# The second mixture's weights are split into halves in another stage, by other engines

**Profile.** One profiled execution on the slowest core, in us unless ns is written; L12 is line 12 of the kernel. 1 busy time (PEld: TensorE's weight loads), 2 busy tenths in 40 slices (PEclk: granted clock), 3 DMA queues, 4 the chain that ended last, 5 costly groups with the idle time before them and its releaser, 6 DMA issues. The chain is left out here.

```text
span 2155.7 us, 52223 instructions
## 1 busy us (share of the span) xinstructions
PE 1733.1 (80%) x16077; PEld 1198.8 (56%) x16077; DVE 1551.9 (72%) x4519; ACT 1427.1 (66%) x3231; POOL 1456.7 (68%) x1570
## 2 busy tenths in 40 slices
PE   6999999799999367777646887777774499999974
PEld 3555555588877245555432444444443377777753
DVE  5888888578887456666545888888885388888854
ACT  5777777488888355556406988888884377777750
POOL 3555656368888647767762788888887267766765
PEclk9999999699999689999957988999986699999985
DMA  6100000211111256666461112111101577777738
GB/s 117 24 0 0 0 0 1 89 57 46 46 45 49 85 154 184 175 177 179 136 247 26 44 56 85 59 56 48 53 30 40 175 230 226 233 232 227 235 115 358
DMA packets 169841, 233.73 MB, mean 108 GB/s; under 512 B 60032, under 2 KB 131957, under 8 KB 162190
## 3 DMA queue, kind: packets, MB, share of 16 engines
q1 hardware_dynamic: 142446, 172.32, 26.4%
q0 software_dynamic: 26880, 52.27, 7.3%
q10 hardware_dynamic: 288, 6.42, 0.7%
HBM read 155.37 MB, written 79.23 MB: 109 GB/s over the span
## 5 line engine op out<-in xcount | busy, mean ns | idle before, releaser
L2591 POOL DMA_INDIRECT expert_out<-moe_yr,moe_to x448 | 494.1, 1103 | 261.2 <-DVE moe_yr L2570 140.0
L1148 POOL DMA_INDIRECT expert_rows<-d_row,d_pos x392 | 384.0, 980 | 117.7 <-issue 94.2
L2506 ACT ACTIVATE moe_ah<-moe_hps,moe_w 128x512 f32<-128x512 f32 (+1 forms) x336 | 230.1, 685 | 201.5 <-PE moe_hps L2456 197.6
L2547 DVE TENSOR_TENSOR moe_hl<-moe_ah,moe_hh 128x512 fp32r<-128x512 f32 (+1 forms) x336 | 235.8, 702 | 98.0 <-ACT moe_hh L2511 92.1
L550 POOL TENSOR_TENSOR window_pr<-window_pr,window_rc 113x392 f32<-113x392 f32 x128 | 108.9, 851 | 107.2 <-DVE window_rc L494 107.2
L1366 PE MATMUL scales_ptps<-ident,scales_pr 113*128 113x113 f32 x512 | 102.4, 304 | 94.8 <-DVE scales_sc L1464 62.5
L2454 PE MATMUL moe_hps<-moe_xh,moe_w 128*128 128x512 f32 (+1 forms) x336 | 138.5, 412 | 33.4 <-DMA moe_w<-moe_split 28.5
L1366 PEld LDWEIGHTS scales_ptps<-ident,scales_pr 113*128 113x128 f32 x512 | 64.6, 156 | 146.9 <-DVE scales_sc L1464 65.4
L2466 PE MATMUL moe_yps<-moe_hh,moe_w 128*128 128x512 f32 (+1 forms) x336 | 144.3, 430 | 0.9 <-DVE moe_hl L2547 0.9
L2442 PE MATMUL moe_xps<-ident,moe_xb 128*128 128x128 f32 x448 | 73.7, 290 | 87.0 <-DMA moe_xb<-expert_rows 86.9
L538 POOL TENSOR_TENSOR window_sc<-window_sc,window_mx 113x392 f32<-113x392 f32 x128 | 107.8, 842 | 50.8 <-DVE window_mx L468 49.9
(11 more groups left out here) (282 smaller groups left out, 5096.4 us busy)
## 6 DMA issues: line engine op xcount, KB each, us to landing
moe_w<-moe_split SPq DMA_DIRECT2D x56, 1026.5 KB
moe_xb<-expert_rows SPq DMA_DIRECT2D x112, 264.0 KB, 3.2
moe_w<-moe_split SPq DMA_DIRECT2D x56, 449.5 KB
c_yy<-expert_out SPq DMA_DIRECT2D x28, 448.0 KB
final_yy<-expert_out SPq DMA_DIRECT2D x28, 448.0 KB
expert_out<-moe_yr,moe_to POOLq DMA_INDIRECT x448
X<-in_x SPq DMA_DIRECT2D x32, 196.0 KB, 2.8
expert_rows<-d_row,d_pos POOLq DMA_INDIRECT x392
```

The costliest lines, as they stand in the source:

```text
L1148: pool.indirect_dma_start(out=self.rows_dram, out_offset=bass.IndirectOffsetOnAxis(ap=self.pos[j][:, i, k:k + 1], axis=0), in_=self.row[j] ...
L2506: act.activation(ah[n % NH][0:P, :], hps[n % 3][0:P, :], func, bias=bias(b, k)[0:P]).then_inc(h_done, 1)
L2547: dve.tensor_tensor(hl[n % NH][0:P, :], ah[n % NH][0:P, :], hh[n % NH][0:P, :].bitcast(F32), ALU.subtract).then_inc(hl_done, 1)
L2591: pool.indirect_dma_start(out=y_dram, out_offset=bass.IndirectOffsetOnAxis(ap=to[j][:, t:t + 1], axis=0), in_=yr[j][:, t, :], in_offset=No ...
```

**Old kernel.**

| | us |
|---|---|
| median of 3 runs | 2164.03 |
| span of the profiled execution | 2155.7 |
| three-scale attention, stretch 1130 to 1590 | 460 |
| first mixture, stretch 760 to 1070 | 310 |
| busy in the span: PE / DVE / ACT / POOL | 1733.1 / 1551.9 / 1427.1 / 1456.7 |

**Reference program.**

```python
x = window_attention(x) + x               # 8 heads, relative bias
x = x + conv_attention(group_norm(x))     # 1 head of 128
t = to_tokens(x)
t = t + self_attention(layer_norm(t))
t = t + mixture2(layer_norm(t))           # 8 experts, top 2, hidden 192, exact gelu
t = t + three_scale_attention(layer_norm(t))   # keys of stride 1, 2 and 4
t = t + mixture3(layer_norm(t))           # 8 experts, top 2, hidden 512, tanh gelu
# a mixture: h = gelu(x @ W1[e] + b1[e]); y = h @ W2[e] + b2[e]; the two picks are weighted and summed
```

**Modification.** The attention stage no longer makes the halves of mixture 3. A new helper, `SplitAhead`, does it inside the blocks of mixture 2, with one buffer each for the raw weights and the two halves: at blocks 3, 9, 15, ... 45 SyncE loads an expert's weights behind the block's own loads, ScalarE makes the high half after that block's output, and VectorE (before: GpSimd) the low half; six blocks later SyncE stores both and then loads the next expert's. The biases go with block 0. The whole diff:

```diff
--- before.py
+++ after.py
@@ -780,7 +780,7 @@
 
 
 
-    def __init__(self, nc, sh, sb, sem, kind, e, wsplit, rows_dram, chunks, xt, small, joint=False, rings=3):
+    def __init__(self, nc, sh, sb, sem, kind, e, wsplit, rows_dram, chunks, xt, small, joint=False, rings=3, splits=True):
 
         self.NR = rings
 
@@ -797,8 +797,10 @@
         self.base8, self.tokens = sb("base8", [C, EXPERTS]), sb("tokens", [C, TILES])
         self.upto8, self.steps, self.blocks = sb("upto8", [C, EXPERTS * EXPERTS]), sb("steps", [C, STEPS]), sb("blocks", [C, NBLK])
         self.pad = sb("pad", [C, BLOCK // C, ROW])
-        self.raw = [sb(f"raw{i}", [C, e.half]) for i in range(2)]
-        self.wh, self.wl = [sb(f"wh{i}", [C, e.half], F32R) for i in range(2)], [sb(f"wl{i}", [C, e.half]) for i in range(2)]
+        self.splits = splits
+        if splits:
+            self.raw = [sb(f"raw{i}", [C, e.half]) for i in range(2)]
+            self.wh, self.wl = [sb(f"wh{i}", [C, e.half], F32R) for i in range(2)], [sb(f"wl{i}", [C, e.half]) for i in range(2)]
         self.st, self.mv = sb("dst", [C, QUAD, 6]), [sb(f"mv{i}", [C, QUAD, 2]) for i in range(2)]
         self.rs = [sb(f"drs{i}", [C, self.wide]) for i in range(2)]
         self.row = [sb(f"row{i}", [C, self.wide, ROW]) for i in range(self.NR)]
@@ -843,6 +845,8 @@
                          (self.upto8, "c_upto8"), (self.steps, "c_steps"), (self.blocks, "c_blocks")):
             sp.dma_start(dst[:, :], self.sh.inputs[src]).then_inc(self.loaded, 16)
         sp.dma_start(self.pad[:, :, :], self.sh.inputs["c_pad"]).then_inc(self.loaded, 16)
+        if not self.splits:
+            return
         sp.dma_start(wsplit[:, :, e.bias_at:e.width], self.bias_in).then_inc(self.b_stored, 16)
         for x in range(EXPERTS + 1):
             if x < EXPERTS:
@@ -862,9 +866,10 @@
         for x in range(EXPERTS):
             n = sp.value_load(self.offs[0:1, x:x + 1], min_val=0, max_val=EXPERTS * REGION - BLOCK)
             sp.dma_start(self.rows_dram[bass.ds(n, BLOCK)].rearrange("(t p) c -> p t c", p=C), self.pad[:, :, :]).then_inc(self.padded, 16)
-        for j in range(2):
-            sp.wait_ge(self.w_stored[j], 32 * EXPERTS // 2)
-        sp.wait_ge(self.b_stored, 16)
+        if self.splits:
+            for j in range(2):
+                sp.wait_ge(self.w_stored[j], 32 * EXPERTS // 2)
+            sp.wait_ge(self.b_stored, 16)
         sp.wait_ge(self.padded, 16 * (EXPERTS + 1))
 
 
@@ -1195,7 +1200,8 @@
         ko, sorted_ = ps("ko", [C, 512]), ps("sorted", [C, 512])
         vps = ps("vps", [C, GI, HP * HD])
         flat_vps = vps[:, :, :].rearrange("c b f -> c (b f)")
-        d = Dispatch(nc, sh, d_sb, sem, kind, e, wsplit, rows_dram, CHUNKS, [sorted_], sorted_[:, 3 * (C + EXPERTS):], joint=True)
+        d = Dispatch(nc, sh, d_sb, sem, kind, e, wsplit, rows_dram, CHUNKS, [sorted_], sorted_[:, 3 * (C + EXPERTS):], joint=True,
+                     splits=False)
         sps = ps("sps", [C, HEADS, 128])
         ptps = ps("ptps", [C, 512])
         ops_ = ps("ops", [C, 512])
@@ -1612,8 +1618,6 @@
                         lower(s)
                     if p == 2:
                         shares(s.ahead(-1))
-                    if p == 0 and due(s.g - 1) and s.g % 3 == 1 and s.g // 3 <= EXPERTS:
-                        d.split_low(pool, s.g // 3 - 1)
                     c = chunk(s, -5)
                     if c is not None and p < d.chunks[c][1]:
                         d.scatter(pool, c, (p,))
@@ -1768,8 +1772,6 @@
                         if c is not None:
                             d.names(act, c)
                             d.second(act, c)
-                        if due(s.g) and s.g % 3 == 0 and s.g // 3 <= EXPERTS:
-                            d.split_high(act, s.g // 3 - 1)
 
             steps(body)
 
@@ -2365,7 +2367,65 @@
                     d.split_high(act, s - 4)
 
 
-def blocks_phase(nc, sh, kind, e, func, wsplit, rows_dram, y_dram):
+class SplitAhead:
+
+
+
+
+
+    FIRST, EVERY = 3, 6
+
+    def __init__(self, sb, sem, e, wsplit, w_in, bias_in):
+        self.e, self.wsplit, self.w_in, self.bias_in = e, wsplit, w_in, bias_in
+        self.raw, self.wh, self.wl = sb("next_raw", [C, e.half]), sb("next_wh", [C, e.half], F32R), sb("next_wl", [C, e.half])
+        self.raw_loaded, self.high, self.low = sem("next_raw_loaded"), sem("next_w_high"), sem("next_w_low")
+        self.w_stored, self.b_stored = sem("next_w_stored"), sem("next_b_stored")
+        assert self.FIRST + self.EVERY * EXPERTS < NBLK
+
+    def expert(self, b, after):
+
+        x, rest = divmod(b - self.FIRST - after, self.EVERY)
+        return x if rest == 0 and 0 <= x < EXPERTS else None
+
+    def transfers(self, sp, b):
+        e = self.e
+        if b == 0:
+            sp.dma_start(self.wsplit[:, :, e.bias_at:e.width], self.bias_in).then_inc(self.b_stored, 16)
+        x = self.expert(b, self.EVERY)
+        if x is not None:
+            sp.wait_ge(self.low, x + 1)
+            sp.dma_start(self.wsplit[x, :, 0:e.half], self.wh[:, :].bitcast(F32)).then_inc(self.w_stored, 16)
+            sp.dma_start(self.wsplit[x, :, e.half:2 * e.half], self.wl[:, :]).then_inc(self.w_stored, 16)
+        x = self.expert(b, 0)
+        if x is not None:
+            if x >= 1:
+                sp.wait_ge(self.low, x)
+            sp.dma_start(self.raw[:, :], self.w_in[x]).then_inc(self.raw_loaded, 16)
+
+    def split_high(self, act, b):
+        x = self.expert(b, 0)
+        if x is None:
+            return
+        act.wait_ge(self.raw_loaded, 16 * (x + 1))
+        if x >= 1:
+            act.wait_ge(self.w_stored, 32 * x)
+        act.activation(self.wh[:, :], self.raw[:, :], ACT.Copy).then_inc(self.high, 1)
+
+    def split_low(self, dve, b):
+        x = self.expert(b, 0)
+        if x is None:
+            return
+        dve.wait_ge(self.high, x + 1)
+        if x >= 1:
+            dve.wait_ge(self.w_stored, 32 * x)
+        dve.tensor_tensor(self.wl[:, :], self.raw[:, :], self.wh[:, :].bitcast(F32), ALU.subtract).then_inc(self.low, 1)
+
+    def all_stored(self, sp):
+        sp.wait_ge(self.w_stored, 32 * EXPERTS)
+        sp.wait_ge(self.b_stored, 16)
+
+
+def blocks_phase(nc, sh, kind, e, func, wsplit, rows_dram, y_dram, next_weights=None):
 
 
 
@@ -2406,6 +2466,7 @@
         y_mm, y_done, t_mm, yr_done = sem("y_mm"), sem("y_out"), sem("y_turned"), sem("y_rows")
         second_done, gate_half, gate_done, to_done = sem("second"), sem("gate_half"), sem("gate"), sem("to")
         sent = [sem(f"sent{i}") for i in range(NY)]
+        ahead = SplitAhead(sb, sem, *next_weights) if next_weights else None
 
         block = ctx.enter_context(nc.Block())
         W1H, W1L, W2H, W2L = 0, e.half, H, e.half + H
@@ -2429,6 +2490,10 @@
                     sp.wait_ge(y_done, b - NW + 1)
                 x = sp.value_load(sh.blk_w[0:1, b:b + 1], min_val=0, max_val=EXPERTS - 1)
                 sp.dma_start(w[b % NW][:, :].bitcast(F32), wsplit[bass.ds(x, 1)].rearrange("a p c -> p (a c)")).then_inc(w_loaded[b % NW], 16)
+                if ahead:
+                    ahead.transfers(sp, b)
+            if ahead:
+                ahead.all_stored(sp)
 
         @block.tensor
         def _(pe):
@@ -2524,6 +2589,8 @@
                         high_x(n // K + 1)
                 if n >= LAG and (n - LAG) % K == K - 1:
                     out_y((n - LAG) // K)
+                    if ahead:
+                        ahead.split_high(act, (n - LAG) // K)
 
         @block.vector
         def _(dve):
@@ -2580,6 +2647,8 @@
                         address(n // K)
                 if n >= LAG + 1 and (n - LAG - 1) % K == K - 1:
                     rows_y((n - LAG - 1) // K)
+                    if ahead:
+                        ahead.split_low(dve, (n - LAG - 1) // K)
 
         @block.gpsimd
         def _(pool):
@@ -2753,7 +2822,7 @@
                 (sh.bg2[:, :], a["L2_ffn_bg"].to_broadcast([C, EXPERTS])),
                 (sh.bg3[:, :], a["L3_ffn_br"].to_broadcast([C, EXPERTS]))])
             conv_tokens_phase(nc, sh, conv, "d2", MOE2, w2, rows_dram)
-        blocks_phase(nc, sh, "moe2", MOE2, ACT.Gelu, w2, rows_dram, y_dram)
+        blocks_phase(nc, sh, "moe2", MOE2, ACT.Gelu, w2, rows_dram, y_dram, (MOE3, w3, a["L3_ffn_W"], a["L3_ffn_b"]))
         with ExitStack() as middle:
             scales, scales_loads = heads_weights(nc, middle, a, "scales")
             combine_phase(nc, sh, "c2", y_dram, scales_loads)
```

**After the run.** The edit cost 1.6% of the run time.

The changed kernel takes 2196.87 us (median of 4 runs, 2191.86 to 2205.2), the kernel before 2163.03 us (median of 4): a ratio of 1.0157, 95% interval 1.014 to 1.0174. It is 34 us slower. The forecast was 2158 us with a range up to 2178 us.

A forecast was written before the change was run, and what follows sets the result against it. Attention's engines were taken to move in lock step, waiting behind each split, and GpSimd to pace the first mixture. Attention -28, engine work +2 and transfers +20 us sum to -6 us: 2158 us, range 2136 to 2178 us.

The forecast's parts named there:

- Removing the splits shortens the attention by 28 us: Three-scale attention: without the eight splits and some of the slow-clock time, the stage gets 28 us shorter.
- the 2.7 us: Three-scale attention: the cost of each split, as everything behind it waits; eight splits make 21.6 us in all.
- the steps of 15.65 us at a granted clock of 0.78: Three-scale attention: slow-clock steps, read as 15.63 us, recurring among the splits; some of their 1.45 us should go too.
- The added work on ScalarE and VectorE is mostly absorbed, 2 us: First mixture: the added subtraction (estimate 1.4 us) and ScalarE copy mostly vanish in idle time; 2 us in total.
- A burst keeps the DMA engines for 5.8 us, and the next tokens queue behind it: First mixture, every sixth block: storing 1.05 MB and loading 0.52 MB takes 5.8 us at 270 GB/s, ahead of the next tokens.
- Slack and overlap leave 2.5 us for each burst: First mixture: seven bursts cost 2.5 us each; with 2.5 us for first load, last store and biases, 20 us.
- The worst case, 2181 us: Whole kernel: tokens 4.6 us late eight times, slow-clock steps stay; -22 + 2 + 37 gives +17 us; slower by over 0.2%: 0.30.

**Why the prediction was wrong.**

The forecast was 2158 us, 6 us faster than before; 2196.87 us was measured, 34 us slower than the kernel before. The main cause is in the first mixture: every sixth block adds a burst of 1.57 MB, the next block's tokens and the scatters in flight around it come late (in the burst that was traced the tokens landed 6.6 us after their issue instead of 3.4 us, and VectorE waited 5.9 us for scatters instead of 1.2 us), and with rings of only three blocks the whole pipeline stops for them. With only the transfers added to the kernel before, it slowed by 49.0 us. With the buffers for weights, tokens and outgoing rows raised from three to five, the changed kernel took 2139.91 us and the one without the change 2158.13 us, and the stage lost 6 us to the change instead of 64 us in the traces.

- **Removing the splits shortens the attention by 28 us.** The direction was right, the size too large: 18.8 us in the traces, 542.0 to 523.2 us. A step of the attention took 16.87 us with a split and 14.18 us without, so the 2.7 us was read correctly. But it was counted eight times: the first split fell where the pipeline was still filling, and the first seven steps took 77.6 us with it and 79.1 us without. And the steps of 15.65 us at a granted clock of 0.78 were counted as a consequence of the splits. They occur as often without them, five or six times. That they stood near split steps in the trace was no evidence.
- **The added work on ScalarE and VectorE is mostly absorbed, 2 us.** Right: this work, added alone to the kernel before, cost 3.4 us (0.9 to 6.7 us), and the copy took 1.05 us, the subtraction 1.21 us.
- **A burst keeps the DMA engines for 5.8 us, and the next tokens queue behind it.** Right as a mechanism. In the trace the engines are full for about 8 us, at about 340 GB/s with what else runs, and the tokens landed 6.6 us after their issue. A part of the lateness was not in the argument: SyncE issued the tokens 4.2 us after the weights instead of 1.9 us, as it had the burst to issue first. With the same bursts issued by ScalarE on its own queue TensorE's wait for tokens fell from 50.3 to 17.2 us in 250 us and the kernel to 2179.17 us. The Trainium skill, page "DMA: Bandwidth & Descriptors", section "Queues, rings and completion order", has each DMA engine take turns between the queues packet by packet. By that rule another queue takes the tokens out of the line but leaves them a share of full engines; the trace agrees, in that the scatters, on a queue of their own in all kernels, held VectorE for 1.2 us at a time before the change, for 2.5 us with the bursts on SyncE's queue and for 2.2 us with them on ScalarE's.
- **Slack and overlap leave 2.5 us for each burst.** This is the step that failed. A burst cost 7.5 us (52.7 us over seven, in the traces). The estimate took slack for granted that the profile before speaks against: GpSimd's scatters and their issue filled 5.2 us of a block of 5.4 us, and TensorE (0.7 us for tokens, which the forecast read as 0.8) and VectorE (1.0 us for scatters) were already waiting for DMA in each block. It also left out what else comes with a burst. The scatters are late as well: VectorE was held for 5.9 us by them, until 1.3 us before the tokens landed, so tokens in time would not by themselves have ended this stop. And the stop lowers TensorE's clock to its half level: the same seventeen matmuls and transposes, from the start of one block's token transposes to the start of the last second-layer product behind them, took 5.19 us at half clock and 2.74 us one block later at full clock. That is 2.4 us more work for TensorE in this burst; how much of it reaches the kernel's time, no run shows by itself. These are the first and the last of them, in both blocks of the changed kernel:

```profile
863.62 1.12 PE L2507 MATMUL moe_xps<-ident,moe_xb 128*128 128x128 f32 x4 [5.66 <-DMA moe_xb<-expert_rows]
...
868.81 0.63 PE L2533 MATMUL moe_yps<-moe_hh,moe_w 96*128 96x512 f32 x1
...
870.29 0.60 PE L2507 MATMUL moe_xps<-ident,moe_xb 128*128 128x128 f32 x4
...
873.03 0.40 PE L2533 MATMUL moe_yps<-moe_hh,moe_w 96*128 96x512 f32 x1
```

- **The worst case, 2181 us.** It had eight bursts at 4.6 us of late tokens each, 37 us, and no term for late scatters, for SyncE's issue or for the clock. The measured time lies 16 us beyond it: seven bursts took 52.7 us in the traces, and another 11.8 us of loss lay before and behind them, where the forecast had 2.5 us for the first load, the last store and the bias transfer. What those 11.8 us are made of stays open.

What stays open: with the same bytes spread over all blocks in pieces of 0.26 MB the kernel took 2176.78 us, still 12 us over the kernel before, and the blocks fell into a pattern of short and long ones for part of the stage. Deeper rings remove the loss even with whole bursts; why the even flow disturbs three-deep rings that much was not tried further. Nor was any ring deepened alone, so the share of tokens, weights and scatters in the loss is open.

**What to carry to other kernels.**

What background transfers cost a pipelined stage depended here on the depth of its rings, and the mean share of the DMA engines did not show it: at a mean share of 0.63 and with three-deep rings 12.6 MB cost about 50 us, and with five-deep rings 6 us. Before moving transfers into a stage, look whether its engines already wait for loads or scatters in each block, as they did here for about a microsecond; if they do, a late landing may be lost time, and deeper rings are worth trying first. Count, too, what the issuing engine spends on the added issues ahead of the stage's own loads. A slow-clock spell that stands beside the thing to be removed is counted only when it is seen to follow from it.

**What was not expected of the hardware.**

- A burst on SyncE's queue also held up GpSimd's scatters on their own queue: VectorE waited 5.9 us for them, where 1.2 us is the average before the change, while the DMA engines showed a share of 0.98 to 1.08.
- After the stop, with TensorE idle for all but 1 us of eight, its granted clock was 0.50 from 861 to 870 us, though TensorE was busy again from 863.6 us. So a stall of 5.7 us made TensorE's next work 2.4 us longer after it had ended.
- Moving the same bursts to ScalarE's queue cut TensorE's wait for tokens by two thirds, yet in 240 us its wait for weights rose from 24.9 to 39.7 us (18.8 us before the change): a part of the lateness moved to another load rather than going away.
- SyncE's three issues of a burst, which wait for no other engine, set back the issue of the next tokens by 2.3 us (4.2 us behind the weights instead of 1.9 us).
